# A compressed interaction network: preparing the first step tile by tile instead of all three tiles at once

## The edit

Step 0 is prepared one tile at a time. The ids of step 0 are laid out so that each gather brings, in the 117 partitions, one of three rows of the same tile; three gathers bring a tile (9 in place of 8, since 8 rows don't divide by 3), and each tile has its own semaphore. Tile 0 alone is expanded, spread by matmuls, multiplied in two instructions (3 and 4 chunks), summed and rounded in the prologue. Tiles 1 and 2 go through the same instructions between the Y chunks of tiles 0 and 1, at the chunk numbers of the tables TILE_..._AT. The splitting of the last two pieces of layer 2's weights on VectorE moves in between Y chunks too, step 1's transpose moves from chunk 2 to chunk 16, its products and sums move to chunks 18 to 28, and the warm-up has 26 matmuls in place of 44. Later steps differ in semaphore counts alone.

The core of the diff:

```diff
+FIRST_GATHERS = -(-SPT // GROUPS)
+FIRST_COLS = FIRST_GATHERS * GROUPS * DIM
+FIRST_IDS = GROUPS * FIRST_GATHERS
+WARM_UP = 26
...
-AT_MULTIPLY_FIRST = [12, 13, 15, 17, 19, 21, 23]
-AT_SUM_FIRST = [15, 17, 19, 21, 23, 25, 26]
+AT_ROWS_FIRST = 16
+AT_MULTIPLY_FIRST = [18, 19, 20, 21, 22, 24, 25]
+AT_SUM_FIRST = [20, 21, 22, 24, 25, 27, 28]
...
+TILE_EXPANDED_AT = {2: 2}
+TILE_ROWS_AT = {2: 1, 4: 2}
+TILE_SPREAD_AT = {2: 1, 11: 2}
+TILE_SPREAD_ON_AT = {3: 1, 12: 2}
+TILE_PAIRS_AT = {3: 1, 13: 2}
+TILE_PAIRS_ON_AT = {4: 1, 14: 2}
+TILE_SUMS_AT = {6: 1, 15: 2}
+TILE_SUMS_ON_AT = {7: 1, 17: 2}
+W1_REST_AT = {2: 4, 4: 5}
...
+                nc.gpsimd.tensor_copy(
+                    rows_now[:, par, :],
+                    rows_sb[:, bass.ds(s * SPT + FIRST_IDS - SPT, SPT)]).then_inc(rows_taken, 1)
             def gather(s, par, pair, which):
...
-                wait(gp, transposed, s - 1)
-                if isinstance(s, int) and s == 2:
-                    gp.wait_ge(by_tile_ready, 1)
+                wait(gp, transposed, s - 2)
                 wait(gp, scratch_written[par], writes_to(par, pair - 1))
                 gp.sem_inc(waits_over, 1)
                 for r in which:
...
-            for r in range(SPT):
+            for r in range(FIRST_IDS):
                 nc.gpsimd.indirect_dma_start(
-                    out=gathered[:, 0, r * DIM:(r + 1) * DIM], out_offset=None, in_=table,
+                    out=first_gathered[:, r * DIM:(r + 1) * DIM], out_offset=None, in_=table,
                     in_offset=bass.IndirectOffsetOnAxis(ap=rows_sb[:, r:r + 1], axis=0),
-                ).then_inc(gather_done[0], 16)
+                ).then_inc(first_done[r // FIRST_GATHERS], 16)
             take_rows(1, 1, 0)
             gather(1, 1, 0, range(SPT))
             take_rows(2, 0, 1)
...
+            def copy_rep(t):
+                act.wait_ge(x0_spread, t * 3 + (1 if t == 0 else 2))
+                wait(act, first_pairs, t * 2)
+                nc.scalar.activation(first_rep, rep_bank(t), ACT.Copy).then_inc(rep_ready, 1)
+            def copy_tile_rows(t):
+                act.wait_ge(transposed_first, t + 1)
+                nc.scalar.activation(x0_rows[:, 0, t, 0:FIELDS],
+                                     x1_ps[:, GROUPS * P:GROUPS * P + FIELDS],
+                                     ACT.Copy).then_inc(rows_copied, 1)
+            def round_tile(t):
+                act.wait_ge(first_summed, t + 1)
+                cols = slice(t * P, (t + 1) * P)
+                nc.scalar.activation(x1_hi[:, 0, cols], x1_ps[:, cols],
                                      ACT.Copy).then_inc(x1_hi_ready, 1)
...
                 for t in range(tiles_of(s)):
+                    if is_first(s):
+                        act.wait_ge(rows_copied, t + 1)
                     for c in range(Y_CHUNKS):
                         at = t * Y_CHUNKS + c
                         if KIND[c] != MULT_V:
                             multiply(s, par, t, c)
+                        if is_first(s):
+                            if at in TILE_ROWS_AT:
+                                copy_tile_rows(TILE_ROWS_AT[at])
+                            if at in TILE_SPREAD_AT:
+                                copy_rep(TILE_SPREAD_AT[at])
+                            if at in TILE_SUMS_ON_AT:
+                                round_tile(TILE_SUMS_ON_AT[at])
                         if has(s, 1):
-                            if at == AT_ROWS:
+                            if at == rows_at(s):
                                 copy_rows(s + 1, 1 - par, pair + par)
...
+            round_w1(0)
+            copy_rep(0)
+            round_w1(1)
+            round_w1(2)
             act.wait_ge(ones_set, 1)
-            copy_rows(0, 0, 0)
-            round_x1(0, 0)
+            copy_tile_rows(0)
+            round_w1(3)
+            round_tile(0)
+            round_w1(4)
+            round_w1(5)
             run_steps(act, step)
...
-                if isinstance(s, int) and s == 0:
-                    dve.wait_ge(rep_ready, 1)
-                    dve.wait_ge(x0_spread, c + 2)
-                    shifted = shifted_bank(c)[0:rows, 0:width]
-                elif isinstance(s, int) and s == 1 and c < FIRST_CHUNKS:
+                if isinstance(s, int) and s == 1 and c < FIRST_CHUNKS:
                     dve.wait_ge(x0_first_loaded, 2 * 16)
...
+            def expand_tile(t):
+                dve.wait_ge(first_done[t], FIRST_GATHERS * 16)
+                shape = [GF, FIRST_GATHERS, GROUPS, DIM]
+                into = by_tile[:, t * FIRST_COLS:(t + 1) * FIRST_COLS]
+                rows = first_gathered[:, t * FIRST_GATHERS * DIM:(t + 1) * FIRST_GATHERS * DIM]
+                nc.vector.tensor_tensor(
+                    into.rearrange("p (g j d) -> p g j d", g=FIRST_GATHERS, j=GROUPS),
+                    rows.rearrange("p (g d) -> p g d", d=DIM).unsqueeze(2).to_broadcast(shape),
+                    group_mask.unsqueeze(1).unsqueeze(3).to_broadcast(shape),
+                    ALU.mult).then_inc(by_tile_ready, 1)
+            def multiply_tile(t, begin, end):
+                dve.wait_ge(rep_ready, t + 1)
+                dve.wait_ge(x0_spread, t * 3 + (2 if begin == 0 else 3))
+                wait(dve, first_summed, t)
+                bank = s_ps[0:GF, P:4 * P] if begin == 0 else rows_ps[0:GF, :]
+                count = end - begin
+                nc.vector.tensor_tensor(
+                    pairs_flat[:, begin * P:end * P].rearrange("p (c w) -> p c w", w=P),
+                    bank.rearrange("p (c w) -> p c w", w=P),
+                    first_rep.unsqueeze(1).to_broadcast([GF, count, P]),
+                    ALU.mult).then_inc(first_pairs, 1)
+            def rest_of_tile(t):
+                cols = slice(t * P, (t + 1) * P)
+                dve.wait_ge(x1_hi_ready, t + 1)
+                nc.vector.tensor_tensor(x1_lo[:, 0, cols], x1_ps[:, cols], x1_hi[:, 0, cols],
+                                        ALU.subtract).then_inc(x1_lo_ready, 1)
+            def sum_tile(t):
+                nc.vector.tensor_reduce(
+                    r0[:, t * SPT:(t + 1) * SPT],
+                    x1_ps[:, t * P:(t + 1) * P].rearrange("p (b d) -> p b d", d=DIM),
+                    axis=AX.X, op=ALU.add).then_inc(r0_ready, 1)
...
                 for t in range(tiles_of(s)):
+                    if is_first(s):
+                        dve.wait_ge(rows_copied, t + 1)
                     for c in range(Y_CHUNKS):
                         at = t * Y_CHUNKS + c
                         if KIND[c] in (MULT_V, ADD_V):
                             accumulate(s, par, t, c)
+                        if is_first(s):
+                            if at in TILE_EXPANDED_AT:
+                                expand_tile(TILE_EXPANDED_AT[at])
+                            if at in TILE_PAIRS_AT:
+                                multiply_tile(TILE_PAIRS_AT[at], 0, FIRST_CHUNKS)
+                            if at in TILE_PAIRS_ON_AT:
+                                multiply_tile(TILE_PAIRS_ON_AT[at], FIRST_CHUNKS, PAIR_CHUNKS)
+                            if at in W1_REST_AT:
+                                rest_of_w1(W1_REST_AT[at])
+                            if at in TILE_SUMS_ON_AT:
+                                rest_of_tile(TILE_SUMS_ON_AT[at])
+                                sum_tile(TILE_SUMS_ON_AT[at])
...
+            expand_tile(0)
             rest_of_w1(0)
-            for c in range(PAIR_CHUNKS):
-                multiply_pairs(0, 0, c)
-                if c != 1 and c < W1_PIECES:
-                    rest_of_w1(c + 1 if c == 0 else c)
-            rest_of_x1(0, 0)
-            sum_x1(0, 0)
+            multiply_tile(0, 0, FIRST_CHUNKS)
+            multiply_tile(0, FIRST_CHUNKS, PAIR_CHUNKS)
+            rest_of_w1(1)
+            rest_of_tile(0)
+            sum_tile(0)
+            rest_of_w1(2)
+            expand_tile(1)
+            rest_of_w1(3)
             run_steps(dve, step)
...
             def transpose_rows(s, par, pair):
-                pe.wait_ge(gather_done[par], (pair + 1) * SPT * 16)
-                wait(pe, rows_copied, s)
+                pe.wait_ge(gather_done[par], gathers_to(par, pair))
+                if isinstance(s, int) and s == 1:
+                    pe.wait_ge(first_pairs, GROUPS * 2)
+                else:
+                    pe.wait_ge(rows_copied, tile_parts(s - 1))
                 nc.tensor.transpose(rows_ps[:, 0:GF], gathered[:, par, :],
                                     identity_sb[:, :]).then_inc(transposed, 1)
...
                 for t in range(tiles_of(s)):
+                    if is_first(s):
+                        pe.wait_ge(x1_hi_ready, t + 1)
+                        pe.wait_ge(x1_lo_ready, t + 1)
                     for c in range(Y_CHUNKS):
                         at = t * Y_CHUNKS + c
                         y_chunk(s, par, t, c)
+                        if is_first(s):
```

(180 more changed lines are left out.)

24 lines of the change are left out of this document (5 added, 19 removed).

## What the kernel has to compute

```python
e = stack([tbl_f[ids[:, f]] for f in range(39)], axis=1)      # [512, 39, 16]
xk = e
for W in (f0, f1, f2):                                         # three layers, 128 filters each
    z = einsum('bfd,bgd->bfgd', e, xk).reshape(b, 39 * g, d)
    xk = einsum('bpd,pm->bmd', z, W)                           # [512, 128, 16]
    outs.append(xk)
h = concatenate([concatenate(outs, axis=1).sum(-1), dense_ctx], axis=1)
h = maximum(h @ W_top1 + b_top1, 0)
h = maximum(h @ W_top2 + b_top2, 0)
y = h @ W_top3                                                 # [512, 1]
```

## The kernel as it stood

| | us |
|---|---|
| time, median of 3 runs | 654.81 (653.75 to 655.09) |
| the profiled execution: its time | 653.43 |
| its span in the trace | 651.6 |
| TensorE busy | 638.3 (98%) |
| VectorE busy | 554.8 (85%) |
| ScalarE busy | 541.2 (83%) |
| GpSimd busy | 382.3 (59%) |

### Its profile

The page is one execution under the profiler, slowest core; times in us unless marked ns, Lnnn a source line. Parts: engine busy times, 40 slices in busy tenths (PEclk is TensorE's granted clock), DMA queues, the critical chain, the costliest instruction groups (busy, mean ns, idle before and its releaser), DMA issues.

```text
span 651.6 us, 13225 instructions
## 1 busy us (share of the span) xinstructions
PE 638.3 (98%) x2641; PEld 484.2 (74%) x2641; DVE 554.8 (85%) x1400; ACT 541.2 (83%) x1893; POOL 382.3 (59%) x341
## 2 busy tenths in 40 slices
PE   6889999999999999999999999999999999999998
PEld 6467777777777777777777777777777777786673
DVE  1688998988989889898998988988989889898982
ACT  4188798998988989889899898998988989898861
POOL 6786675565665656665766665566655656333430
PEclk9899999999999999999999999999999999999999
DMA  6173123022130230212202113022130330202100
GB/s 229 18 209 98 37 69 101 11 92 82 23 97 11 91 98 8 96 26 77 99 12 91 44 59 98 12 91 69 35 97 11 92 95 11 95 4 77 57 1 0
DMA packets 29801, 42.75 MB, mean 66 GB/s; under 512 B 16772, under 2 KB 25468, under 8 KB 27313
## 3 DMA queue, kind: packets, MB, share of 16 engines
q1 hardware_dynamic: 24019, 41.18, 19.4%
q0 software_dynamic: 5632, 1.35, 2.4%
q10 hardware_dynamic: 130, 0.00, 0.0%
HBM read 39.23 MB, written 1.91 MB: 63 GB/s over the span
## 4 chain that ended last, share of the span: by engine, by line
PE 91%; DVE 3%; ACT 2%; issue 2%; POOL 1%; DMA 1%; DVEq 0%; ACTq 0%
PE y_ps L775 21%; PE y_ps L774 21%; PE y_ps L776 21%; PE x_ps L760 14%; PE s_ps L784 5%; PE y_ps L861 1%; PE y_ps L860 1%; POOL gathered L445 1%; PE y_ps L862 1%; ACT prod L505 1%; PE y_ps L876 1%; DVE acc_v L642 1%; PE y_ps L867 1%; DVE acc_v L635 1%; DVE pairs L599 1%
## 5 line engine op out<-in xcount | busy, mean ns | idle before, releaser
L505 ACT ACTIVATE prod<-y_ps,x_rows 128x128 f32<-128x128 f32 x1216 | 338.0, 392 | 42.8 <-PE y_ps L776 36.3
L774 PE MATMUL y_ps<-w_hi,x_hi 128*128 128x512 f32 (+1 forms) x640 | 308.1, 481 | 1.8 <-ACT x_hi L478 1.2
L420 POOL TENSOR_TENSOR acc_g<-acc_g,prod 128x512 f32<-128x512 f32 x128 | 174.9, 1366 | 170.9 <-ACT prod L505 169.5
L775 PE MATMUL y_ps<-w_lo,x_hi 128*128 128x512 f32 (+1 forms) x640 | 249.6, 390 | 0.0
L776 PE MATMUL y_ps<-w_hi,x_lo 128*128 128x512 f32 (+1 forms) x640 | 249.1, 389 | 0.0
L635 DVE SCALAR_TENSOR_TENSOR acc_v<-y_ps,x_rows,acc_v 128x128 f32<-128x128 f32 x768 | 215.3, 342 | 4.8 <-PE y_ps L776 2.4
L410 POOL DMA_INDIRECT gathered<-in_table,rows_now x168 | 179.7, 1070 | 54.0 <-issue 31.7
L642 DVE TENSOR_TENSOR acc_v<-acc_v,prod 128x512 f32<-128x512 f32 (+1 forms) x192 | 135.8, 707 | 52.5 <-ACT prod L505 51.7
L774 PEld LDWEIGHTS y_ps<-w_hi,x_hi 128*128 128x128 f32 x640 | 120.3, 188 | 45.6 <-ACT x_hi L478 1.8
L775 PEld LDWEIGHTS y_ps<-w_lo,x_hi 128*128 128x128 f32 x640 | 120.7, 189 | 40.4
L776 PEld LDWEIGHTS y_ps<-w_hi,x_lo 128*128 128x128 f32 x640 | 120.2, 188 | 25.6
(11 more groups left out here) (80 smaller groups left out, 285.2 us busy)
## 6 DMA issues: line engine op xcount, KB each, us to landing
x_shifted<-x_scratch SPq DMA_DIRECT2D x20, 1228.5 KB
x_rep<-x_scratch SPq DMA_DIRECT2D x21, 175.5 KB
x_diag<-x_rows SPq DMA_DIRECT2D x176, 7.5 KB
gathered<-in_table,rows_now POOLq DMA_INDIRECT x168
S<-in_w SPq DMA_DIRECT2D x6, 416.0 KB, 7.3
w_raw<-in_w SPq DMA_DIRECT2D x1, 1344.0 KB, 7.1
x_scratch<-gathered SPq DMA_DIRECT2D x21, 58.5 KB
wt_sb<-in_wt SPq DMA_DIRECT2D x1, 768.0 KB
```

The costliest lines, as they stand in the source:

```text
L420: nc.gpsimd.tensor_tensor(acc_g[:, tp, 0:width], acc_g[:, tp, 0:width], prod[:, SLOT[c], 0:width], ALU.add).then_inc(g_op, 1)
L505: last = nc.scalar.activation(into[:, i * CROSS:(i + 1) * CROSS], y_bank(c)[:, i * CROSS:(i + 1) * CROSS], ACT.Copy, scale=x0_rows[:, par, ...
L774: mm(y, hi, w1_hi[:, w], start=True, stop=False)
L775: mm(y, hi, w1_lo[:, w], start=False, stop=False)
```

## Measured

The edit cost 1.3% of the run time.

The changed kernel takes 662.66 us (660.99 to 665.32) against 654.80: slower, at a ratio of 1.0129 (95% interval 1.0102 to 1.0155). The traced execution took 665.32 us, the longest of the four, so its trace shows more loss (11.9 us) than the medians (7.9 us).

The account below looks back on a forecast made before the run. TensorE, 98% busy, was taken as the bound. Lag of 1.3 us, with narrow sums and transpose 3.1, plus 1 for the clock, made about 4 us slower: 658.9 us, range 655.3 to 662.0.

Parts of the forecast that it names:

- The main cause: Step 0: GpSimd's two adds for tile 0 stay behind gathers, VectorE's merge waits to about 41.7, TensorE idles from about 31 us.
- the sum of what this costs: Step 0: TensorE's later going on, tile 2's narrow sums, the transpose and a slower clock make about 4 us slower.
- The start of Y at 16 us: Step 0 on TensorE: three gathers in place of eight let tile 0's first Y chunk start at about 16 us, before 30.30.
- The lag, 1.3 us: Step 0, behind tile 0's merge: TensorE goes on with tile 2 at 44.8 in place of 43.51, 1.3 us lost.
- The narrow sums and the transpose, 1.8 us: Step 0 on TensorE: seven narrow sums of tile 2, 1.5 us, and the transpose, 0.3 us, still to come.
- The lower clock, 1 us: Step 0, behind TensorE's idle time: its clock comes back slowly, put at 1 us more from a mean granted clock of 0.68.
- Nothing lost or won back behind step 0: Steps behind step 0: TensorE has no idle time there, so it can't win the loss back; no further loss was counted.
- The other side, 648 us: Step 0: VectorE reaches tile 2's products unheld by the adds, most of the early start survives, about 648 us; faster 0.15.

## Review

### Why the prediction was right on the direction and too small in size

**The main cause is the one forecast, and it is shown.** The forecast was that GpSimd's two adds for tile 0 stay behind the gathers, that VectorE's merge waits for them, and that TensorE, though it starts 10 us earlier, stands still until tile 2's products come, which are queued on VectorE behind that merge. In the trace of the changed kernel the merge waits 10.37 us for GpSimd and TensorE is idle for 10.30. With only those two adds moved ahead of step 2's gathers that idle time shrank to 1.11 us and the median fell from 662.66 to 656.79 us, which is 5.9 of the 7.9 us lost.

**The step that failed is the sum of what this costs.** It came to 4.1 us: 1.3 of lag when TensorE goes on with tile 2's sums, 1.8 for tile 2's narrow sums and a transpose, 1 for the lower clock, and nothing in the steps behind, where TensorE was taken to be without idle time. In the trace these are 3.63, about 1.4, 2.65 and 3.29 us. The last, a wait in step 1 that the sum put at nothing, is the largest miss.

**The start of Y at 16 us.** It was 20.06. This cost nothing: the early chunks still ended long before the hole did.

**The lag, 1.3 us.** The merge of tile 0 was forecast at 41.7 and TensorE's going on at 44.8, against 43.51 before. Measured were 42.76 and 47.14: 3.63 us. GpSimd's second add came 2.29 us later than before (41.38 against 39.09), not one gather's 1.3: single gathers took 1.49 to 1.87 us in place of 1.00 (at 17.96, 23.79 and 27.28); the reason was not tested. And the fold behind the merge took 1.52 us beside a GpSimd add that began at 44.36, in place of 0.41.

**The narrow sums and the transpose, 1.8 us.** About right: at full clock three and four narrow sums held TensorE for 0.59 and 0.81 us (those of tile 1), and behind a transpose the next matmul started 0.03 us later (69.30 to 69.33).

**The lower clock, 1 us.** It is 2.65 us: with TensorE kept at work through the hole by small matmuls, the stretch from tile 2's first sum to the Y chunk behind its last took 3.04 us at a granted clock of 1.00, in place of 5.69. (0.50 us of that went into another wait in that run, so that up to step 1 it was 2.15 us shorter.) The forecast took its 1 us from the mean granted clock of a 5 us stretch, 0.68, which doesn't tell how long the slow stretch behind the hole would be.

These terms make 7.7 of the 8.57 us lost in step 0. Two short waits for VectorE, at step 1's first sum (55.55) and first Y chunk (67.12), are 0.5 more; about 0.4 us stays unassigned.

**Nothing lost or won back behind step 0.** Nothing was won back, but 3.29 us more were lost in step 1 of the trace. VectorE waits there for the load of step 2's rows. The load waits for the last of step 1's products, which the change moves from chunk 23 to 25. Even so it went out 4.36 us ahead of step 2's transpose, in place of 4.90: only 0.5 us later than before. The larger part is that it took 9.62 us, where it was there within 7.2 us before. What made it longer no run isolates; in four of the other runs it took 7.55 to 8.87 us. With step 1's products at chunks 18 to 22 and the hole left in, the load went out 6.50 us ahead, the wait went and the time fell from 662.66 to 660.15 us.

**The other side, 648 us.** The forecast allowed for it if VectorE weren't held by the adds for tile 0. It needed more than that: with those two adds moved alone the same wait came back at tile 1 (TensorE idle for 5.08 us) and the kernel took 656.79. With the adds of all three tiles of step 0 on time, step 1 began at 53.78, 5 us ahead of the kernel before, and the kernel still took 657.18 us, because the load of step 2's rows went out no earlier (55.91): the last of step 2's gathers took 6.87 us beside the loads of the MLP's weights and of the diagonal. With the products earlier as well and the MLP's loads put behind step 2's rows the gather took 2.42 us and the kernel 651.70. The early start brings Y forward, but not the gathered rows that the next steps need.

Not settled: how the difference between the traced loss (11.9 us) and that of the medians (7.9) is spread over the terms; the trace is of the slowest of the four executions, and its long load may be part of that.

### What to carry to other kernels

When a stage is started earlier, list for each engine in program order what stands ahead of the first thing that the stage will ask of it; here two adds behind 24 gathers undid a 10 us earlier start. Then follow the supply of the next stage (gathers, scratch, loads) as well: if that doesn't move, the lead turns into a wait one stage later. A hole on TensorE cost its length here and, behind it, the stretch at the lower clock (5.69 us in place of 3.04). Read that price as the extra time of such a stretch, and not from the mean clock of a window.

### What the runs showed of the hardware

TensorE came out of 10.30 us of idle time at a granted clock of 0.50, with 0.43 us from matmul to matmul, and was back at 0.23 after 5.7 us, as in the run without the idle time, where the granted clock was 1.00. That is the lower and the higher of its two levels, 1.2 and 2.4 GHz. The Trainium skill, page "TensorE: Matmul & The Clock Gate", section "What's actually happening", knows these two levels alone; the trace agrees.

VectorE's fold (two SBUF inputs) took 1.52 us where a GpSimd add of two SBUF operands began 0.04 us before it, and 0.41 us before the change; in the run with small matmuls in the hole it again took 1.52 us beside an add that began 0.05 us before it. The Trainium skill, page "SBUF — State Buffer", section "Who interferes with whom", says that a VectorE instruction with two SBUF inputs contends with a GpSimd instruction that reads SBUF; the trace agrees, and the 1.1 us more are about the 1.27 us of that add. Not expected either: a gather of 117 rows of 64 bytes landed 2.42 us after its start with few other transfers (DMA share 0.11 in 45 to 50 us), and 6.87 us after it beside the loads of weights and of the diagonal (0.80).
